# Run-wide carries and four-column source slots in a four-layer graph kernel

### Which function is being tuned?

```python
dst = jnp.minimum((100000 * jax.random.uniform(..., (25000,)) ** 2.0).astype(jnp.int32), 99999)
...
def step(f, _):                                  # layer 0, ten times
    f = f * src_norm[:, None]
    agg = jax.ops.segment_sum(f[src], dst, num_segments=n)
    f = (1.0 - ALPHA) * (agg * dst_norm[:, None]) + ALPHA * feat0
...
# layer 2, the relations
msg = jnp.einsum('eb,ebo->eo', w_comp[etype], jnp.einsum('ei,bio->ebo', x, weight))
x_hat = x @ A1_w.T + A1_b
y_hat = y @ A2_w.T + A2_b + rel_emb[etype]
a = jnp.tanh(jax.nn.relu(jnp.sum(x_hat * y_hat, axis=-1) / scale))
nei = jax.ops.segment_sum(a[:, None] * msg, dst, num_segments=N)
...
# layer 3
aggr = jax.ops.segment_sum(node_feat[src] * edge_attr[:, None], dst, num_segments=num_nodes)
```

### What does the change do?

The carry passes of the five destination sums, of the list sums and of one attention sum are done by `carry_run`: a loop whose trip count is found at run time from the longest run that crosses a partition border (`runs`, a maximum over partitions, a value loaded into a register), two operations over 28 columns and 32 features in each trip. The relation embedding gets its second bias once, in its table of 86 rows, instead of in each round's 28 columns. The scores are reduced straight into their array, and scaled and clipped once for all columns. Source rows go to the output in seven slots of four columns (three groups of slots, one semaphore each); the first seven are filled in the norm stage before, the others inside the relation groups, one for each group. Some semaphores are merged.

```diff
@@ vector: the passes
             def segment_sums(src3, dst3, width, mask, first, T=T, enter=None):
                 st.do(V.tensor_copy(pmask[:, 0:T], mask[:, :]))
-                st.do(V.tensor_copy(pfirst[:, 0:T], first[:, :]))
+                if not enter:
+                    st.do(V.tensor_copy(pfirst[:, 0:T], first[:, :]))
...
             def list_carry(v, cs, z, zw, count):
...
-                pr8 = prod[:, 0:2 * CU * D].rearrange("p (j w) -> p j w", w=D)
-                with cs.trip_loop(2) as i:
-                    f = lfirst[:, bass.ds(i * (2 * CU), 2 * CU)].unsqueeze(2).to_broadcast([P, 2 * CU, D])
-                    zz = z[:, bass.ds(i * (2 * CU * zw), 2 * CU * zw)].rearrange("p (j w) -> p j w", w=zw)[:, :, 0:D]
-                    cs.seq(V.tensor_tensor(pr8, f, mid(bank[7][:, 0:D], 2 * CU), ALU.mult))
-                    dve.sem_inc(tick, 1)
-                    cs.seq(V.tensor_tensor(zz, zz, pr8, ALU.add))
-                    dve.sem_inc(tick, 1)
+                carry_run(z, lfirst, zw)
...
+            st.do(V.tensor_reduce(runs[:, 0:1], dbak[:, :], AX.X, ALU.max))
+            st.do(V.tensor_reduce(runs[:, 1:2], dfirst[:, :], AX.X, ALU.add))
+            st.do(V.tensor_scalar(t1[:, :], dstf[:, :], dstf[:, T - 1:T], None, ALU.is_equal))
+            st.do(V.scalar_tensor_tensor(out=t2[:, :], in0=srcf[:, :], scalar=float(N), in1=NS3[:, :, 3], op0=ALU.is_lt,
+                                         op1=ALU.mult))
+            st.wait()
+            st.do(V.tensor_reduce(runs[:, 2:3], t1[:, :], AX.X, ALU.add))
+            st.do(V.tensor_reduce(runs[:, 3:4], t2[:, :], AX.X, ALU.max))
+            st.do(V.tensor_tensor(runs[:, 1:2], runs[:, 1:2], runs[:, 0:1], ALU.mult))
+            st.wait()
+            st.seq(V.scalar_tensor_tensor(out=runs[:, 2:3], in0=runs[:, 2:3], scalar=tm[:, 0:1], in1=runs[:, 3:4],
+                                          op0=ALU.mult, op1=ALU.max))
+            st.seq(V.tensor_tensor(tl[:, 0:1], runs[:, 1:2], runs[:, 2:3], ALU.max))
+            column_max(car[:, 0:1])
+            st.seq(V.tensor_scalar(runs[:, 0:1], car[:, 0:1], (RC0 - 1) / 2, 1.0 / RC0, ALU.add, ALU.mult))
+            st.seq(V.tensor_scalar(runs[:, 0:1], runs[:, 0:1], MAGIC, None, ALU.add))
+            st.seq(V.tensor_scalar(trips_i[5][:, :], runs[:, 0:1], -MAGIC, 1.0, ALU.add, ALU.max))
+            rn = Steps(dve, s_run, dve.value_load(trips_i[5][0:1, 0:1], min_val=1, max_val=ROUNDS))
+
+            def carry_run(flat, flags, w=D, last=False):
+
+                with rn.trip_loop(2) as i:
+                    at_ = i * -RC0 + (T - RC0) if last else i * RC0
+                    e = prods[:, :, :].rearrange("p a b -> p (a b)")[:, 0:RC0 * D].rearrange("p (t d) -> p t d", d=D)
+                    rows = flat[:, bass.ds(at_ * w, RC0 * w)].rearrange("p (t d) -> p t d", d=w)[:, :, 0:D]
+                    rn.seq(V.tensor_tensor(e, flags[:, bass.ds(at_, RC0)].unsqueeze(2).to_broadcast([P, RC0, D]),
+                                           mid(bank[7][:, 0:D], RC0), ALU.mult))
+                    dve.sem_inc(tick, 1)
+                    rn.seq(V.tensor_tensor(rows, rows, e, ALU.add))
+                    dve.sem_inc(tick, 1)
+
+            sums_of_dst = lambda src3, dst3, flat: segment_sums(src3, dst3, D, dmask, dfirst,
+                                                                enter=lambda first: carry_run(flat, first))
+            spread_of_dst = lambda: spread_back(S3, D, dend, dstf, enter=lambda flags: carry_run(S, flags, last=True))
...
-            segment_sums(Y3, S3, D, dmask, dfirst)
+            sums_of_dst(Y3, S3, S)
...
-                spread_back(S3, D, dend, dstf)
+                spread_of_dst()
...
+            def enter_sorted(first):
+
+                carry_run(SA, first)
+                st.seq(V.scalar_tensor_tensor(out=SA3[:, CW - 1, :], in0=bank[7][:, 0:D], scalar=first[:, CW - 1:CW],
+                                              in1=SA3[:, CW - 1, :], op0=ALU.mult, op1=ALU.add))
+
-            segment_sums(SA3, SA3, D, smask, sfirst, T=CW, enter=add_first)
+            segment_sums(SA3, SA3, D, smask, sfirst, T=CW, enter=enter_sorted)
@@ vector: the relations
+            st.seq(V.tensor_tensor(relf[:, NB:RW], relf[:, NB:RW], b_b2[:, :], ALU.add))
             st.seq(V.tensor_copy(rel3[:, 0, :], relf[:, :]))
...
             def relation_groups(i):
-                rel = chunk(RB, i, RW)[:, :, NB:RW]
-                st.seq(V.tensor_tensor(rel, rel, mid(b_b2[:, :], RC), ALU.add))
...
-                    st.do(V.tensor_reduce(sc4[:, :], pr3, AX.X, ALU.add))
+                    st.do(V.tensor_reduce(t1[:, bass.ds(g * GT, GT)], pr3, AX.X, ALU.add))
...
-                    st.do(V.tensor_scalar(t1[:, bass.ds(g * GT, GT)], sc4[:, :], 1.0 / D ** 0.5, 0.0, ALU.mult, ALU.max))
...
-            st.do(V.memset(tl[:, 0:1], 0.0))
-            st.wait()
+            st.seq(V.tensor_scalar(t1[:, :], t1[:, :], 1.0 / D ** 0.5, 0.0, ALU.mult, ALU.max))
@@ scalar: the source slots
-            norm_acts(XS, sq_2, both=True)
+            def out_src_fill(g, j):
+
+                for t in range(GT):
+                    A.activation(oring_row(j, t), XS[:, bass.ds(g * (GT * D) + t * D, D)], ACT.Copy,
+                                 scale=rr[:, bass.ds(g * GT + t, 1)])
+                A.activation(oidx[:, j * GT:(j + 1) * GT], osi[:, bass.ds(g * GT, GT)], ACT.Copy).then_inc(s_oslot, 1)
+
+            def first_slots(i):
+
+                for j in {1: (0, 1), 2: (2,), 3: (3,), 4: (4,), 5: (5,), 6: (6,)}.get(i, ()):
+                    out_src_fill(j, j)
+
+            norm_acts(XS, sq_2, first_slots, both=True)
...
                 A.activation(xt[:, b, :], bank[4 + b][:, 256:256 + P], ACT.Copy).then_inc(s_xtc[1], 1)
+                if slot_next:
+                    slot_next()
                 act.wait_ge(s_xyu, done(g))
...
-            def out_src_round(i):
-                for b in range(2):
-                    act.wait_ge(s_oland[b], i * (16 * U) + 16 * U)
-                    act.sem_inc(tick, 1)
-                    out_src_fill(i * 2 + (2 + b), b)
-
-            for b in range(2):
-                out_src_fill(b, b)
-            groups(act, relation_group, out_src_round)
+            def next_slot(i, m, j, of_slot):
+
+                if j == of_slot[0]:
+                    act.wait_ge(s_oland[m], i * (16 * GT * len(of_slot)) + 16 * GT * len(of_slot))
                     act.sem_inc(tick, 1)
+                out_src_fill(i * RG + (RG + j), j)
+
+            with act.Fori(0, ROUNDS - 1) as i:
+                for m, of_slot in enumerate(SLOT_GROUPS):
+                    for j in of_slot:
+                        relation_group(i * RG + j, j, False, lambda: next_slot(i, m, j, of_slot))
+            for j in range(RG):
+                relation_group((ROUNDS - 1) * RG + j, j, j == RG - 1)
```

More of the change, by code:

```diff
@@ L248, in gnn_resnorm @@
         zr = sb("zr", [P, CU + 1, D])
-        oring, oidx = (z4w[:, 0:U * D], e4w[:, 0:U * D]), sb("oidx", [P, 2, U], I32)
+        SLOT_GROUPS = ((0, 1), (2, 3), (4, 5, 6))
+        oidx = sb("oidx", [P, RC0], I32)
+        oring_row = lambda j, t: (z4w, e4w)[j // 4][:, ((j % 4) * GT + t) * D:((j % 4) * GT + t + 1) * D]
         rr = c1
@@ L256, in gnn_resnorm @@
         trips_i = [sb(f"trips{v}", [P, 1], I32) for v in range(6)]
+        runs = sb("runs", [P, 4])
         wcol, winv, wgap = sb("wcol", [P, 1]), sb("winv", [P, 1]), sb("wgap", [P, 1])
@@ L296, in gnn_resnorm @@
         prod = prods[:, 0, :]
-        pr2, pq2, sc4 = sb("pr2", [P, GT * D]), sb("pq2", [P, GT * D]), sb("sc4", [P, GT])
+        pr2, pq2 = sb("pr2", [P, GT * D]), sb("pq2", [P, GT * D])
         car = sb("car", [P, D])
@@ L328, in gnn_resnorm @@
         s_bd = sem("basis_weights_loaded")
-        s_zr = sem("zero_row_set")
         s_ztab = sem("zero_rows_written")
@@ L336, in gnn_resnorm @@
         s_rank = sem("rank_steps")
+        s_run = sem("end_run_steps")
         s_tick = [sem(f"tick_{e}") for e in ("pool", "act", "dve", "pe", "sp")]
@@ L340, in gnn_resnorm @@
         s_ohu = sem("onehots_used")
-        s_hist = sem("histogram_done")
+        s_hist = sem("histogram_and_bases_done")
         s_tot = sem("totals_ready")
-        s_base = sem("bases_ready")
         s_nt = sem("node_table_ready")
@@ L395, in gnn_resnorm @@
         s_ltabw = [sem(f"list{v}_sums_written") for v in range(2)]
-        s_pay, s_payw = sem("payload_ready"), sem("payload_written")
-        s_oslot, s_oland = sem("out_src_slot_ready"), [sem(f"out_src_written{b}") for b in range(2)]
+        s_payw = sem("payload_written")
+        s_oslot, s_oland = sem("out_src_slot_ready"), [sem(f"out_src_written{m}") for m in range(len(SLOT_GROUPS))]
         s_fst, s_fget = [sem(f"list_rows_moved{h}") for h in range(2)], [sem(f"list_rows_landed{h}") for h in range(2)]
@@ L405, in gnn_resnorm @@
```

(78 more changed lines are left out.)

### Where does the old version spend its time?

The page is one execution under the profiler, slowest core; times in us unless marked ns, Lnnn a source line. Parts: engine busy times, 40 slices in busy tenths (PEclk is TensorE's granted clock), DMA queues, the critical chain, the costliest instruction groups (busy, mean ns, idle before and its releaser), DMA issues.

```text
span 2834.5 us, 24933 instructions
## 1 busy us (share of the span) xinstructions
PE 536.7 (19%) x3578; PEld 340.6 (12%) x3578; DVE 2001.7 (71%) x3750; ACT 621.8 (22%) x1382; POOL 1726.3 (61%) x1741
## 2 busy tenths in 40 slices
PE   5760000471000000000003032320355450000000
PEld 3330000371000000000003011210122220000000
DVE  7777888788735555528998574279778788678772
ACT  7972333130000000000003023431333430100000
POOL 6777767777466665544757776650465550707776
PEclk9995555796555555555556565555555555555555
DMA  6003332100121122212121101110000001110000
GB/s 222 13 12 99 99 94 83 31 13 12 57 13 30 19 20 24 28 10 103 24 64 21 60 10 10 59 60 0 5 7 6 7 8 46 23 3 10 9 9 9
DMA packets 100895, 101.69 MB, mean 36 GB/s; under 512 B 58169, under 2 KB 92649, under 8 KB 98929
## 3 DMA queue, kind: packets, MB, share of 16 engines
q0 software_dynamic: 53664, 20.91, 8.1%
q1 hardware_dynamic: 46864, 80.15, 7.9%
q10 hardware_dynamic: 320, 0.20, 0.0%
HBM read 38.06 MB, written 60.81 MB: 35 GB/s over the span
## 4 chain that ended last, share of the span: by engine, by line
DVE 41%; issue 18%; POOL 12%; DMA 8%; PE 6%; ACT 3%; DVEq 3%; ACTq 1%; POOLq 0%; SPq 0%
POOL ring L780 3%; POOL cring L475 3%; POOL out_dram L491 2%; DVE YW L1258 2%; DMA cring<-sums_by_list,cidx 2%; DVE RB L1258 1%; PE banks L2701 1%; POOL attention_by_edge L880 1%; POOL ring L873 1%; DVE banks L1089 1%; DVE banks L1099 1%; DVE SW L1095 1%; DVE SW L1094 1%; DVE SW L1104 1%; DVE SW L1389 1%
## 5 line engine op out<-in xcount | busy, mean ns | idle before, releaser
L491 POOL DMA_INDIRECT out_dram<-ring,ridx x196 | 210.5, 1074 | 128.6 <-DVE ridx L2181 68.5
L500 POOL DMA_INDIRECT XS<-in_x_dram,xsi x196 | 199.7, 1019 | 70.2 <-issue 62.3
L500 POOL DMA_INDIRECT SW<-node_table,srci x196 | 200.3, 1022 | 66.1 <-issue 66.1
L500 POOL DMA_INDIRECT XD<-in_x_dram,xdi x196 | 196.1, 1001 | 62.7 <-issue 62.7
L899 POOL DMA_INDIRECT out_dram<-z4w,oidx x98 | 96.3, 982 | 223.9 <-ACT oidx L2455 194.2
L475 POOL DMA_INDIRECT cring<-sums_by_list,cidx x128 | 123.6, 966 | 106.7 <-issue 76.3
L2570 PE MATMUL banks<-tl,dcar 128*128 128x32 f32 (+1 forms) x14 | 4.4, 404 | 779.4 <-DVEq L1371 596.4
L2488 PE MATMUL banks<-YW 128*128 128x392 f16 x784 | 140.3, 333 | 45.3 <-ACT YW L2265 45.3
L780 POOL DMA_INDIRECT ring<-x_by_edge,aidx x96 | 101.0, 1052 | 58.9 <-issue 28.5
L2240 ACT ACT_TABLE_LOAD x22 | 28.2, 1283 | 411.6 <-DVEq L1059 411.6
L1002 DVE TENSOR_SCALAR YW<-YW,b_d 128x784 f16<-128x784 f16 x196 | 82.7, 422 | 46.8 <-PE banks L2488 44.8
(11 more groups left out here) (602 smaller groups left out, 3438.6 us busy)
## 6 DMA issues: line engine op xcount, KB each, us to landing
SW<-in_x_dram SPq DMA_DIRECT2D x20, 625.0 KB
out_dram<-SW SPq DMA_DIRECT2D x20, 625.0 KB
sums_by_list<-RB SPq DMA_DIRECT2D x2, 1800.0 KB
sums_by_edge<-RB SPq DMA_DIRECT2D x1, 3528.0 KB, 9.8
sums_by_list<-RB SPq DMA_DIRECT2D x2, 1600.0 KB
XS<-in_x_dram,xsi POOLq DMA_INDIRECT x196
list_values_by_edge<-RB SPq DMA_DIRECT2D x1, 3136.0 KB
attention_by_edge<-RB SPq DMA_DIRECT2D x1, 3136.0 KB
```

Of the source, the lines that this page charges most:

```text
L491: pool.indirect_dma_start(out=table, out_offset=off, in_=ring_row(h, j, w), in_offset=None, bounds_check=limit, oob_is_err=False).then_inc ...
L500: pool.indirect_dma_start(out=dest[:, t * w:(t + 1) * w], out_offset=None, in_=table, in_offset=bass.IndirectOffsetOnAxis(ap=idx[:, t:t + ...
```

### How long did it take before?

| | before |
|---|---|
| median of 3 runs | 2836.77 us |
| the profiled execution's time, its span | 2836.26 us, 2834.5 us |
| VectorE busy | 2001.7 us (71%) |
| GpSimd busy | 1726.3 us (61%) |
| ScalarE busy | 621.8 us (22%) |
| TensorE busy | 536.7 us (19%) |
| the chain that ended last | VectorE 41%, issue 18%, GpSimd 12%, DMA 8%, TensorE 6% |

### Faster or slower?

Change in run time: -3.2%.

| | time | against before |
|---|---|---|
| before | 2837.11 us (2835.66 to 2837.78) | |
| after | 2744.7 us (2743.55 to 2746.12) | ratio 0.9675, interval 0.9658 to 0.9692 |

The account below looks back on a forecast made before the run. Bound mostly by VectorE, its chain running through five carry passes, list carries and relation groups: 2836.8 - 60 - 14 - 40 + 6 = 2729 us, rounded up to 2732 for losses at stage borders, range 2712 to 2757.

Parts of the forecast that it names:

- The trip count: In the carry passes: a run at the first row boundary has about 16 edges, so one trip, about 3 us with waits.
- The other side: Trip count of seven, all 196 columns: about 35 + 135 us more, time near 2970 us; chance of slower 0.03.
- Each pass gives 12 us, five give 60.: VectorE's five 32-wide carry passes, 14.6 to 15 us each: 12 us saved per pass, 60 in all.
- The list carries: Carries of lists 0 and 1, 21 short trips: one wide trip each saves about 9 us once, 0.7 us seven times, 14 in all.
- The set-up of the trip count: Before the first pass: ten small operations, a transpose and a register load cost 6 us.
- The relation stage: Relation groups: slot copies moved and bias add removed save 5.5 us per round end, 33, and 7 at the start.
- The removed score operation gives nothing.: Relation groups: removing 0.18 us 49 times saves nothing; a loop through ScalarE and TensorE sets the 6.05 us period.
- The attention sum: The attention carry gets shorter, but GpSimd's scatters end after it: nothing gained.

### Why was the prediction right, and where its sum was off?

The change takes 92.4 us off (2837.1 to 2744.7 us), where 105 us were forecast with a range of 80 to 125. The main cause of the gain is in two parts. The passes that add a carry, the sum or value from the neighbouring partition, visit 28 columns instead of 196: with this part alone the kernel took 2785.7 us, 51 us less than before. And ScalarE no longer stops between the rounds of the relation stage to copy two large slots of source rows: with the relation part alone, in which this is the main change, it took 2798.3 us, 38 us less.

- **The trip count.** It was read from the inputs that a run at a partition border has about 16 edges, so one trip. In the trace the two operations of the new pass run once for each of 14 calls. The other side, seven trips at a time near 2970 us, was sized rightly: with seven trips forced the kernel took 2963.5 us.
- **"Each pass gives 12 us, five give 60."** This is the step that was mis-sized. Three of the five gave 12.2 to 12.4 us. The spread (the pass from the other end) in the ten-step layer gave about 7, since VectorE then waits for rows that GpSimd fetches: a wait of 3.4 us there is new, and a second one grew by 2.6 us, though it varies by as much between runs. The pass after the attention rows gave nothing: put back to its old form alone it left the time at 2746 us. There ScalarE and TensorE are still in a chain of relation rows (look-ups of the relation table for four columns of edges), 3.85 us each, ten of them placed behind this pass's carry, and VectorE waits for ScalarE's next square. That wait was 14.0 us before and 26.9 us after. With five of the ten rows moved ahead of the carry it was 7.6 us, and the kernel took 2727.2 us. The prediction said that the chain that ended last runs through all five passes. In the trace of before it runs through four: behind the fifth pass's carry it goes through the relation rows, from 1848.2 to 1886.8 us, past the pass. So the premise was wrong for this pass, and the profile of before showed it. The passes gave 44 us instead of 60.
- **The list carries**, 14 us forecast. List 0, seven short trips to one wide one, gave 8.8 us (9 forecast). The seven carries of list 1, two short trips to one wide one, gave 2.1 us where 4.9 were forecast: the wide trip has two operations of 1.09 us, the two short ones four of 0.42 us, and only the gaps of one trip go.
- **The set-up of the trip count**, 6 us forecast: 4.5 us in the trace of after (703.23 to 707.77 us). The first product starts 3.3 us later than in the trace of before, since in the trace of after VectorE comes to this place 1.2 us sooner.
- **The relation stage**, 40 us forecast. Right in size and in its parts: the groups run in 296.3 instead of 331.1 us from the first to the last, 35 us less where 33 were forecast, and the first one starts 5.3 us sooner after the norm stage, where 7 were forecast. That the slots of source rows give nearly all of it follows by subtraction, no run moved them alone. The bias add put back costs 3.1 us, not 7.6, since it falls partly into waits.
- **"The removed score operation gives nothing."** Right: put back, the time is 2745.0 us. The reason given, a loop through ScalarE and TensorE that sets a group's period, was right too. ScalarE waited for VectorE before it copied ahead; with that copy moved one group later the kernel took 2708.6 us, and only then did the score operation cost 4.8 us.
- **The attention sum**, forecast as nothing because GpSimd ends later: right, by the traces. VectorE's product ahead of this layer starts at 1546.8 instead of 1585.9 us, 39.1 us sooner, and the attention rows are loaded 39.3 us sooner, so nothing was won between. VectorE's wait for those rows grew from 83.2 to 88.8 us in place of it. No run put this sum back alone.

The sum as measured, by the chain that ended last: +3.3 (set-up) - 12.4 - 12.4 - 12.2 (three passes) - 7.0 (the ten-step spread) - 0 (the attention spread) - 8.8 - 2.1 (list carries) - 39.3 (the relation stage) = -90.9 us, against -108 before the forecast was rounded up by 3 us. Of the 17 us between, 17 are the two spreads, 3 the list carries and 1 the relation stage; the cheaper set-up gives 3 back, and the three other passes 1.

### What carries over to other kernels?

To cost a faster operation on the chain, look for the next wait behind it and ask whether what ends that wait hangs on the operation. If it does not, the wait takes the gain: here a pass 12.4 us shorter made a wait of 14.0 us one of 26.9 us, and the time stayed the same. And an engine that is busy for 71% of the span is not on the chain all that time; the chain that ended last, read through in order of time, tells for each operation. A pass that a scan needs only near a partition border should visit only the columns of the longest run, found at run time if it is cheap; the form may cost more per column (20.6 us against 14.7 for all of them) and still win. In a loop over three engines, a copy that waits for its reader belongs behind the copies for the next step; as long as it stood before them here, removing an operation of 0.18 us from each group on the busiest engine changed nothing (2745.0 us with it, 2744.7 without).

### What was not expected?

ScalarE's copy of the self rows of one group, moved behind its copies for the next group, gave 36 us where 22 were expected (2708.6 us), so that a relation group takes 5.43 us instead of 6.07 us, though VectorE was already busy for 70% of the span. And moving five rows of a small chain between three engines, without any less work, gave 17.5 us. Together the two bring the kernel to 2689.2 us.
